# Four partial sums of the second plain layer made between rounds of the first, and held in DRAM

### What does this kernel compute?

```python
for wa, ba, wb, bb in layers:                                   # three layers
    agg = jax.ops.segment_sum(x[src], dst, num_segments=n)      # a plain sum over edges
    h = x + agg
    h = jnp.maximum(h @ wa + ba, 0.0) @ wb + bb
    x = jnp.maximum(h, 0.0)
```

### What does the change do?

- After rounds 2, 3, 4 and 5 of the first sum, TensorE takes 12, 14, 22 and 18 source tiles of rounds 1, 2, 3 and 4 of the second sum. The source tiles' features are finished by then, as the first sum's network writes them (now with the Relu applied).
- The first two of these groups multiply the fp32 features as they are ("plain"), the other two use the two parts as before. ScalarE copies each group's result out of PSUM, and a DMA stores it in DRAM (`held`). They are loaded again in the second sum's first round, and a product with the identity adds each to its round, which has so many steps less.
- The first sum's strips have 7 landing places and no longer 13.
- Half of the wipe of `planes[1]` moves into the first attention network.
- VectorE weighs the first 98 columns for `planes[1]` when the first sum's steps begin in its program, and the next 98 after the last early group; before, it weighed all 196 at once ahead of the steps.
- In the first network's tail, VectorE's counting no longer waits for scatters; the statistics of the rows are pipelined otherwise; the copy of the rows goes out quad by quad from ScalarE's queue and no longer behind the wipes.
- The rows of run ends have places for all quads, so that their gathers wait for none to be used.
- The code for scattering weights' columns after the next network is there, but its share is empty (`BEFORE_LATE` equals the number of batches).

```diff
-RING = 13
-UNITS_AHEAD = 10
+EARLY = ((2, 1, 12), (3, 2, 14), (4, 3, 22), (5, 4, 18))
+PLAIN = 2
+EARLY_BANKS = (2, 3, 4, 6)
+BEHIND = 10
...
+def count_steps(layers):
+    first, second, third = layers
+    groups = []
+    for r in range(len(ROUNDS)):
+        groups.append((first, r, range(TILES), None))
+        groups += [(second, d, range(n), e) for e, (after, d, n) in enumerate(EARLY) if after == r]
+    groups += [(second, r, range(HELD[r][1] if r in HELD else 0, TILES), None) for r in range(len(ROUNDS))]
+    groups += [(third, r, range(TILES), None) for r in range(len(ROUNDS))]
...
+    def begin_group(self, pe, step):
+        m, r = self.m, step.r
+        if step.early is not None:
+            pe.wait_ge(m.s_out.sem, self.after.at(m.s_out, quads_by(EARLY[step.early][0] - 1)))
+            if step.early:
+                pe.wait_ge(m.s_spilled.sem, m.s_spilled.at(4 * step.early))
+            return
...
+    def add_held(self, pe, r):
+        m = self.m
+        e, _ = HELD[r]
+        pe.wait_ge(m.s_slab.sem, m.s_slab.at(16 * 2 * len(EARLY)))
+        for k in range(self.blocks):
+            for _, i, tiles in quads_of(r):
+                nodes = len(tiles) * P
+                m.nc.tensor.matmul(m.psum[:, self.bank(r, k, i), 0:nodes], m.identity[:, :], m.slab(e)[:, k, i * QUAD * P:i * QUAD * P + nodes],
+                                   start=False, stop=False)
...
+    def spill(self, act, step):
+        m = self.m
+        self.wait_used(act, step.p)
...
+                m.s_spilled.up(m.nc.scalar.copy(m.bounce(k)[:, i * QUAD * P:i * QUAD * P + nodes],
+                                                m.psum[:, self.bank_of(step, k, i), 0:nodes]))
...
+def weighed_by(steps, p):
+
+    last_early = max(step.p for step in steps if step.early is not None)
+    rest = [step for step in steps if step.sums.alone is None and step.early is None]
+    if p <= last_early:
+        return EACH
+    if p < rest[0].p:
         return 2 * EACH
...
-            count.weigh(0, 2 * EACH)
-            weighed = 2 * EACH
...
+            weighed = 0
...
                 if head.first and b:
                     wipe(m, sp, 0, wiped_by(b - 1, batches), wiped_by(b, batches))
+                    wipe(m, sp, 1, wiped_by(b - 1, batches) // 2, wiped_by(b, batches) // 2)
...
-            wait_scattered(m, dve, k + 1)
             count.unit(k + 1)
...
-        wipe(m, sp, 1, 0, TILES)
-        sp.wait_ge(m.s_normal_kept.sem, m.s_normal_kept.at(QUADS))
-        m.s_kept.up(sp.dma_start(by_tile(m.kept), self.x), 16)
+        wipe(m, sp, 1, TILES // 2, TILES)
...
-                if g >= END_QUADS:
-                    used = g - END_QUADS + 2
-                    pool.wait_ge(m.s_end_used.sem, m.s_end_used.at(used))
```

More of the change, by code:

```diff
@@ L1 @@
 from contextlib import ExitStack
+from dataclasses import dataclass
 import math
@@ L1253, in bring, with plain, ends @@
             m.s_stored.up(sp.dma_start(self.result[full * P:N, :], m.x[0:N - full * P, full, :]), 16)
+@dataclass(eq=False)
+class Step:
+    sums: object
+    take: dict
+    r: int
+    s: int
+    early: object
+    p: int
+    j: int
+    size: int
+    cast: object = None
+    parted: object = None
+    own: object = None
+    laid: int = 0
+    replaced: object = None
+    @property
+    def plain(self):
+        return self.early is not None and self.early < PLAIN
+    @property
+    def ends(self):
+        return self.j == self.size - 1
 class CountSums(PlaneSums):
@@ L1265, in __init__, with by_vector @@
         self.wide = blocks > 1
[L1266 to L1275, removed]
+    def by_vector(self, r, s):
+        return not self.wide and self.alone is None and (r * TILES + s) % 5 == 2
     def counts(self):
@@ L1310, in width_of, with ring @@
-    def width_of(self, n):
-        a, b = self.columns(n // TILES)
-        return b - a
[L1314 to L1319, removed]
+            return self.landing(step)
+        strips = self.m.plain_strips if step.plain else self.m.strips
+        return strips[:, step.cast % STRIPS, :]
+    def ring(self, step):
+        return self.m.ring[step.parted % 2]
@@ L1336, in wait_strip @@
[L1336 to L1346, removed]
-        m = self.m
[L1348 to L1376, removed]
@@ new lines, in bring_again @@
+    def bring_again(self, sp, step):
+        m, r, s = self.m, step.r, step.s
+        if (r, s) == (0, 20):
+            sp.wait_ge(m.s_sum.sem, self.at(m.s_sum, 0))
+            m.s_again.up(sp.dma_start(m.kept_rows(range(SETTLED)), by_tile(m.kept)[:, 0:SETTLED, :]), 16)
+        if (r, s) == (1, 20):
+            sp.wait_ge(m.s_product.sem, self.at(m.s_product, 0))
+            m.s_again_last.up(sp.dma_start(m.kept_rows(range(SETTLED, TILES)), by_tile(m.kept)[:, SETTLED:TILES, :]), 16)
+        if r >= 2 and s == 20:
+            self.again.store(sp, beside_round(r - 1))
@@ new lines, in begin_group @@
+    def begin_group(self, pe, step):
[5 more added lines that the diff above has]
+            return
+        if r == 0 and self.after:
+            pe.wait_ge(m.s_drained.sem, self.at(m.s_drained, 0))
+            pe.wait_ge(m.s_spilled.sem, m.s_spilled.at(4 * len(EARLY)))
+        apart = 1 if self.wide or self.alone is not None else 2
+        if r >= apart:
+            pe.wait_ge(m.s_drained.sem, self.at(m.s_drained, self.blocks * quads_by(r - apart)))
@@ L1401, in step @@
+    def step(self, pe, step):
+        m, nc = self.m, self.m.nc
+        r, s = step.r, step.s
+        self.wait_laid(pe, step)
+        if step.own is not None:
+            pe.wait_ge(m.s_own.sem, m.s_own.at(step.own + 1))
+        if step.j == 0:
+            self.begin_group(pe, step)
+        if step.parted is not None:
+            pe.wait_ge(m.s_low.sem, m.s_low.at(step.parted + 1))
+        elif step.plain:
+            self.wait_made(pe, step)
         elif r == 0 and self.after and s in first_tiles():
-            pe.wait_ge(m.s_out.sem, self.after.at(m.s_out, quad_of(s) + 1))
@@ L1403, in step @@
-        strip, fixed = self.strip(n), (0 if r else P)
+            self.wait_made(pe, step)
+        strip, fixed = self.strip(step), (0 if r else P)
         parts = m.row_parts if self.alone is not None else (m.high, m.low_part)
         for k in range(self.blocks):
-            for part in range(len(parts)):
-                if self.wide:
-                    rows = self.ring(n)[:, part, k * P:(k + 1) * P]
+            for part in range(1 if step.plain else len(parts)):
+                if step.plain:
+                    rows = self.source(s)[:, k * P:(k + 1) * P]
+                elif self.wide:
+                    rows = self.ring(step)[:, part, k * P:(k + 1) * P]
@@ L1409, in step @@
                 else:
                     rows = parts[part][:, s, :]
-                begin = s == 0 and part == 0
+                begin = step.j == 0 and part == 0
+                ends = step.early is not None and step.ends and part == (0 if step.plain else len(parts) - 1)
+                own = self.is_own(r * TILES + s) and step.own is None
+                if own and step.plain:
+                    i, c = divmod(s - sum(ROUNDS[:r]), QUAD)
+                    nc.tensor.matmul(m.psum[:, self.bank_of(step, k, i), c * P:(c + 1) * P], rows, m.identity[:, :], start=False, stop=False)
@@ L1414, in step @@
                     a = fixed + i * QUAD * P
-                    mm = nc.tensor.matmul(m.psum[:, self.bank(r, k, i), 0:nodes], rows, strip[:, a:a + nodes], start=begin, stop=False)
+                    mm = nc.tensor.matmul(m.psum[:, self.bank_of(step, k, i), 0:nodes], rows, strip[:, a:a + nodes], start=begin, stop=ends)
                 if r == 0:
@@ L1418, in step @@
                                           stop=(s == TILES - 1 and part == len(parts) - 1))
-                if self.is_own(n) and not own:
+                if own and not step.plain:
                     i, c = divmod(s - sum(ROUNDS[:r]), QUAD)
-                    mm = nc.tensor.matmul(m.psum[:, self.bank(r, k, i), c * P:(c + 1) * P], rows, m.identity_b[:, :], start=False, stop=False)
+                    mm = nc.tensor.matmul(m.psum[:, self.bank_of(step, k, i), c * P:(c + 1) * P], rows, m.identity_b[:, :], start=False, stop=False)
@@ new lines, in store_spilled, with bring_slabs @@
+    def store_spilled(self, sp, e):
+        m = self.m
+        sp.wait_ge(m.s_spilled.sem, m.s_spilled.at(4 * (e + 1)))
+        for k in range(2):
+            m.s_spill_stored.up(sp.dma_start(m.held[e, :, k, :], m.bounce(k)), 16)
+    def bring_slabs(self, sp, step):
+        m = self.m
+        self.wait_used(sp, step.p - step.j - 1)
+        sp.wait_ge(m.s_last.sem, counted_by(EPOCHS - 1))
+        sp.wait_ge(m.s_spill_stored.sem, m.s_spill_stored.at(16 * 2 * len(EARLY)))
+        for e in range(len(EARLY)):
+            for k in range(2):
+                m.s_slab.up(sp.dma_start(m.slab(e)[:, k, :], m.held[e, :, k, :]), 16)
@@ L1675, in net_before @@
```

(187 more changed lines are left out.)

268 lines of the change are left out of this document (149 added, 119 removed).

### What did one profiled run look like?

The page is one execution under the profiler, slowest core; times in us unless marked ns, Lnnn a source line. Parts: engine busy times, 40 slices in busy tenths (PEclk is TensorE's granted clock), DMA queues, the critical chain, the costliest instruction groups (busy, mean ns, idle before and its releaser), DMA issues. The chain is left out here.

```text
span 7094.3 us, 45427 instructions
## 1 busy us (share of the span) xinstructions
PE 3686.6 (52%) x13778; PEld 2245.5 (32%) x13778; DVE 2980.6 (42%) x6586; ACT 1732.0 (24%) x2167; POOL 3404.1 (48%) x3349
## 2 busy tenths in 40 slices
PE   3000000140134455999899881000105999999999
PEld 2000000010011112577777770000103555555554
DVE  3756566546655551035555634545457100000111
ACT  2333333011100000146566662222224000000000
POOL 4777775646666675046665627777773000000000
PEclk6555555565566666999999995555557999999999
DMA  4565554599211112544344763333335888888888
GB/s 109 201 217 182 197 191 152 178 385 372 84 40 45 55 49 67 152 120 108 102 113 143 209 203 102 110 107 98 107 98 173 269 295 295 292 298 293 294 303 272
DMA packets 551335, 1255.80 MB, mean 177 GB/s; under 512 B 119278, under 2 KB 281684, under 8 KB 542388
## 3 DMA queue, kind: packets, MB, share of 16 engines
q1 hardware_dynamic: 430116, 1126.46, 46.7%
q0 software_dynamic: 119952, 125.65, 7.6%
q10 hardware_dynamic: 1024, 0.79, 0.1%
HBM read 873.83 MB, written 378.71 MB: 177 GB/s over the span
## 5 line engine op out<-in xcount | busy, mean ns | idle before, releaser
L839 POOL DMA_INDIRECT plane<-total,cell x1568 | 1614.4, 1030 | 1164.2 <-DVE passing L816 524.4
L471 POOL DMA_INDIRECT gb<-rows,src x1564 | 1587.4, 1015 | 588.5 <-issue 542.9
L1016 PE MATMUL psum<-gb,big 128*128 128x512 f32 (+1 forms) x4116 | 1585.9, 540 | 3.3 <-DVE turned L1200 1.4
L1016 PEld LDWEIGHTS psum<-gb,big 128*128 128x128 f32 x4116 | 768.9, 190 | 719.2 <-issue 503.2
L1415 PE MATMUL psum<-gb,row_part 128*128 128x512 f16 (+1 forms) x2058 | 517.8, 388 | 736.0 <-DMA gb<-plane 367.4
L1415 PE MATMUL psum<-strips,ring 128*128 128x512 f32 (+1 forms) x2744 | 624.5, 381 | 56.7 <-DVE ring L1450 33.0
L2489 ACT COPY gb<-turned 128x1632 f32<-128x1632 f32 (+3 forms) x138 | 450.9, 3268 | 728.2 <-DVE turned L2584 398.9
L1435 ACT CAST strips<-gb 128x896 fp32r<-128x896 f16 (+1 forms) x617 | 573.6, 947 | 159.3 <-PE psum L1415 53.7
L2510 PE MATMUL psum<-identity,end_top 128*8 128x128 f32 (+1 forms) x2 | 0.7, 374 | 1173.3 <-DVE end_top L2590 1173.3
L1415 PEld LDWEIGHTS psum<-strips,ring 128*128 128x128 f32 x2744 | 492.2, 192 | 136.5 <-issue 75.0
L2878 PE MATMUL psum<-w_L_gnn_skip_W,turned 128*128 128x128 f32 x98 | 39.0, 501 | 930.0 <-ACT big L2892 516.8
(11 more groups left out here) (420 smaller groups left out, 4621.2 us busy)
## 6 DMA issues: line engine op xcount, KB each, us to landing
gb<-plane SPq DMA_DIRECT2D x882, 448.0 KB
gb<-plane SPq DMA_DIRECT2D x882, 224.0 KB
plane<-turned SPq DMA_DIRECT2D x49, 3200.0 KB
plane<-turned SPq DMA_DIRECT2D x49, 1600.0 KB
gb<-plane SPq DMA_DIRECT2D x147, 512.0 KB
runs<-gb SPq DMA_DIRECT2D x33, 1748.0 KB
runs<-gb SPq DMA_DIRECT2D x33, 1610.0 KB
gb<-plane SPq DMA_DIRECT2D x147, 256.0 KB
```

The source lines that it names most:

```text
L471: m.s_rows[b % BUFS].up(nc.gpsimd.indirect_dma_start(m.batch(b, columns, row)[:, j, 0:width], None, table, bass.IndirectOffsetOnAxis(ap=m. ...
L839: done.up(m.nc.gpsimd.indirect_dma_start(plane, bass.IndirectOffsetOnAxis(ap=m.cell[:, r:r + 1], axis=0), total[:, r:r + 1], None), 16)
L1016: mm = nc.tensor.matmul(m.psum[:, self.bank(r, 0, i), 0:nodes], rows, slot[:, a:a + nodes], start=(s == 0), stop=False)
```

### How long did it take before?

| what | value |
|---|---|
| time, median of 3 | 7089.98 us (7085.91 to 7102.96) |
| the profiled execution, its own time | 7096.11 us |
| the profiled execution, its span | 7094.3 us |
| first network (attention) | to about 1200 us |
| its tail, wipe of the second table, first plain sum | about 1200 to 3054 us |
| second plain sum, 343 steps | 3054 to 3834 us |
| third plain sum | 3834 to about 4260 us |
| busy over the span: PE, DVE, ACT, POOL | 52%, 42%, 24%, 48% |

### Did it help?

New time over old: 1.0135, so slower.

| | median us | lowest to highest |
|---|---|---|
| before | 7086.93 | 7074.43 to 7102.96 |
| changed | 7185.96 | 7159.87 to 7204.72 |

The ratio is 1.0135, with a 95% interval of 1.0115 to 1.0155: the change makes the kernel slower by about 99 us. The profiled execution took 7169.06 us, and its span is 7167.0 us, against 7094.3 us before; its 73 us more are less than the 99 us between the medians.

The account below looks back on a forecast made before the run. TensorE was taken to set the pace from 1902 us to the third plain sum's end. The second sum ending at 3706 against 3834 gave 128 us, less 15 taken off: 6977 us, 8 times in 10 between 6890 and 7075.

Parts of the forecast that it names:

- TensorE has little true idle time between rounds, and early groups in the slow stretch mostly displace the first sum's own rounds: First sum on TensorE: while GpSimd scatters without pause, 18 matmuls in 50 us, against 261 at full clock once scatters stop.
- The second sum loses 66 steps at 780 / 343 = 2.27 us, 150 us: Second sum: 66 of 343 steps leave it, 150 us saved; the remaining 277 steps take 630 us, plus 13 for held sums.
- The groups cost 14 plain steps at 3.3 us, 40 at 2.27 us, and 15 us of copies: First sum after round 3: three rounds at 74 us and these groups with copies take 373 us, ending at 3063.
- Only 98 columns of weights are scattered at once, so the slow stretch ends 140 us sooner: First sum's start: 98 columns scattered at once, not 196, at 70 in 100 us; slow stretch ends about 140 us sooner.
- The first sum starts some 130 us earlier: First sum's 367 us wait for a strip: with half the wipe gone and the rows' copy freed, some 130 us earlier.
- 15 us off for wipes that slow the first network's gathers, and for denser scatters: First network's gathers and scatters of now denser weights: 15 us taken off the 128 us gain.
- The way to the other side: Denser scatters starve TensorE in the second sum, wipes cost GpSimd 3%: 128 us lost and 30 more, 7120 us; slower 0.11.

### Why was the prediction wrong?

Forecast were 6977 us, from 6890 to 7075, and faster; measured were 7185.96 us, slower. The main cause is that the early groups, 66 steps of the second sum taken between rounds of the first, cost more than they gave back. 54 of the 66 stand where TensorE had no idle time, so three rounds of the first sum became 106 us longer; the second sum became only 77 us shorter, and the third 32 us longer. Between two kernels that differ in the groups alone, the one with them took 7203.89 us and the one without 7110.88. The second cause is a side effect in the tail of the second attention network: with GpSimd's waits alone put back there, the changed kernel took 7139.70 us, 46 us less. Without the groups and with these waits it took 7073.05 us, beside 7093.67 for the kernel before; so the two losses are the 99 us and some 20 more, which the rest of the change gives back.

The step of the forecast that failed most is the second sum: it was to take 643 us and took 720. Against the forecast's other terms, round 3 of the first sum ended 32 us later (2722 and not 2690 us), the rest of that sum took 40 us more (413 and not 373), the third sum 24 and the tail 33 us more than before, where the forecast had no term. Less the 15 us that it took off for wipes and scatters, this is nearly the whole miss of the profiled execution, which took 7169 us.

- **"TensorE has little true idle time between rounds, and early groups in the slow stretch mostly displace the first sum's own rounds": true behind the slow stretch, not shown in it.** While GpSimd scatters without a pause, TensorE does 18 matmuls in 50 us; when the scatters stop it does 261, at full clock and without a gap. The groups of 14, 22 and 18 steps fall behind that point. Rounds 4, 5 and 6 of the first sum took 73 us each before, and 115, 109 and 103 us with a group ahead of each and no scatters beside them. The forecast did price them in full. In the slow stretch itself the group of 12 lay where all 196 columns were scattered first. It is 12 x 3.02 = 36 us of matmuls at full clock, and the end of round 3 came 11 us later with it than without, less than the 36 us by which single executions of the same code differ there.
- **The second sum loses 66 steps at 780 / 343 = 2.27 us, 150 us: wrong, the step that failed.** 2.27 us was the sum's length over its steps, and it holds the dense products between them, which do not go away. A step by itself is shorter: in rounds 1 to 6 of that sum ScalarE began the parts of one 1.65 us (median) after those of the one ahead. By that, 66 steps are 109 us, and the four rounds that lost them did become 106 us shorter (344 against 450, in the pair that differs in the groups alone). The sum won 77 us only (713 against 790), as its other three rounds, with all their steps, became 28 us longer (364 against 336). The third sum lost 32 us, so 45 us net. VectorE's weighing goes by steps, and with fewer steps in four rounds more of the scatters fall beside the others: 221 and not 193 in those three rounds, 163 and not 131 beside the third sum. Without any scatters of weights the three rounds took 325 us, with the same held sums to load and add. That the moved scatters made these rounds longer fits all of this; it was not tested by moving them alone.
- **The groups cost 14 plain steps at 3.3 us, 40 at 2.27 us, and 15 us of copies: too high.** This is 152 us for three groups; they cost 106 us (41, 36 and 29). A plain step took 42.26 / 14 = 3.02 us, and one with two parts 30.07 / 18 = 1.67 us, as much as in the second sum. So a plain early step costs nearly twice what it saves, and one with parts wins nothing. The 2.27 us that made the saving too large made this term too large as well, so the two errors cancel in part.
- **Only 98 columns of weights are scattered at once, so the slow stretch ends 140 us sooner: right as a reading, worth nothing.** The scatters ended at about 2650 us and not 2800. But the next 98 came in one burst in the first sum's last round, which took 189 us, where the same 516 matmuls took 103 us in a kernel that had no burst there. The forecast priced that round and its group at about 115 us, though the diff says that the next 98 follow the last group. So the first sum took 413 us behind round 3 and not 373: 86 more for the burst, 46 less for the groups. With VectorE weighing all 196 columns at the start again, the time was 7203.89 us, no better: moving the scatters did not save their cost.
- **The first sum starts some 130 us earlier: right, and hardly a gain.** It started 120 us earlier, at 1783 us. But round 2 ended at 2589 us, where the forecast had 2490 and the kernel before 2644. Rounds 0 to 3 crawl until the scatters end, and these do not end sooner for the start: without groups they ended at about 2780 us and the first sum at 3028, against about 2790 and 3054 before.
- **15 us off for wipes that slow the first network's gathers, and for denser scatters: the wipes were no matter, another thing was.** The first network's last gather came at 1208 us and not 1207, though the DMA share of its stretch from 200 to 400 us rose from 0.61 to 0.78. The gathers of run ends in the second attention network's tail had lost their waits; the forecast has no term for that hunk, and it cost 33 us of the trace.
- **The way to the other side**, "the denser scatters starve TensorE in the second sum too", is in part what happened. Without any scatters of weights that sum took 641 us and not 720. The kernel before paid for them too, and over the whole sum they are hardly denser than before (427 scatters in 720 us, 455 in 786). But they crowd in the rounds that kept all their steps, and beside the third sum, as told above.

That unpaced indirect DMAs of GpSimd slow the other engines is shown by three pairs of kernels: with and without the scatters of weights (the first sum's last round 189 and 102 us), with the burst in that round and ahead of it (189 and 103 us), with gathers in a row and with pauses between them (35 and 137 VectorE instructions in 40 us). By what path they do is not shown. The Trainium skill (Runtime: NRT & Kernel Launch, Instruction fetch mechanics) says that an engine's sequencer loads instructions by its own DMAs in blocks of 16 KiB, 256 instructions, and that this is mostly hidden. The trace agrees in the size of a load: the instruction queue q8 moved 1.82 MB in 111 packets over the span before, 16.4 KB each. Such loads alone do not explain the stalls: between 2740 and 2800 us of the kernel before, that queue moved one packet, while TensorE stopped some 2.3 us ahead of every matmul. With the weight loads between them counted, it began one instruction each 1.40 us, beside one scatter each 1.28 us. The timeline of its matmuls in that stretch:

```profile
2774.07 0.48 PE L1415 MATMUL psum<-gb,row_part 128*128 128x384 f16 x1 [2.21 <-issue]
2776.87 0.26 PE L1421 MATMUL psum<-identity_b,row_part 128*128 128x128 bf16 x1 [2.32 <-issue]
2779.67 0.58 PE L1415 MATMUL psum<-gb,row_part 128*128 128x512 f16 x1 [2.54 <-issue]
2782.47 0.48 PE L1415 MATMUL psum<-gb,row_part 128*128 128x384 f16 x1 [2.22 <-issue]
```

### What carries over to other kernels?

An engine that is busy 40% of a stretch need not be free for 60% of it: look at what ends its idle time, and when that is "issue" beside a stream of indirect DMAs, do not count the idle time as room. Look also at where the added work will stand: here 54 of 66 steps came where the engine was already full. Price a step that is taken out of a sum by its own distance to the next one, not by the sum's length over its steps, and price it with full weight where it is put in. A stream beside a sum does not get shorter with the sum: look at which rounds it will crowd instead. When waits of GpSimd are taken away, ask what the other engines did in its pauses; and when a burst of it is moved, look for the place where it lands.

### What did the runs show of the hardware?

- 98 indirect scatters of GpSimd (each of 128 cells), with the weighing for them, cost 86 us in one round: 189 us for 515 matmuls, against 103 us for 516 without them. It is the scatters: with the weighing and without the scatters the round took 102 us. The DMA engines were not full: their share was 0.32, against 0.56 without.
- Beside scatters that followed each other each 1.28 us, TensorE began one instruction (weight load or matmul) each 1.40 us, where it did 261 matmuls in 50 us without them.
- VectorE did 35 instructions in 40 us beside 32 gathers in a row (one each 1.25 us), 137 in 40 us beside 18 gathers with pauses between them, and 154 in 40 us behind the last one.
- TensorE's granted clock was 0.73 over the round with the burst, and 1.00 over the same round without. It is at the lower level (0.50, 1.2 GHz) from 2750 to 2800 us before the change, where TensorE waits ahead of each matmul, and at the upper one (1.00, 2.4 GHz) in the rounds behind it.
- The half of the wipe that was added to the first network (200 to 400 us: DMA share 0.61 before, 0.78 after) slowed neither its gathers (156 in both) nor its VectorE (113 instructions in both).
